# Attention over 64-token sets on eight cores: keys and queries projected for four tiles at once, with another order of the steps

## Chip, cores and metric

The kernel runs on all eight NeuronCores of one Trainium2 chip, each with an eighth of the batch and the same program. The metric is the device time of the slowest core in microseconds, for one execution.

## What is computed

512 sets of 64 tokens with 128 features; 8 heads of 32 features, softmax over the 64 tokens of a set, a residual product and a relu, all in fp32. Cut to what matters:

```python
Q = einsum('bnd,hdk->bhnk', x, W_Q); K = ... W_K; V = ... W_V     # x: 512 x 64 x 128
scores = einsum('bhnk,bhmk->bhnm', Q, K) * 32 ** -0.5
ctx = einsum('bhnm,bhmk->bhnk', softmax(scores), V).reshape(512, 64, 256)
return relu(ctx + x @ W_res)
```

## The kernel before

A core has 4096 tokens, 32 tiles of 128 (two sets each), worked on in 16 *pairs* of tiles, q = 0 to 15 (`LAST` is 15). x comes transposed (features on the partitions). Each fp32 operand of a projection is split into a rounded part (`x_hi`, `w_hi`) and the rest (`x_lo`, `w_lo`), both fp32r, and a projection is the sum of three products (`three_products`, line 273; its matmul is line 280).

The work of one pair goes through these stages:

- **Keys and queries** (TensorE, lines 283 and 300): for each of two chunks of 128 output features three products with w stationary and the pair's 256 columns of x moving, into `kq_banks` (keys in the first bank, queries in the second). ScalarE copies them to `kT` and `qT` (lines 436, 440), two buffers each, used in turn by the pairs.
- **Scores** (TensorE, `first_scores` and `second_scores`, 32 small products each, line 317), into `score_banks`, of which there is one set. VectorE takes the maxima (line 552), subtracts them (`shift`, line 561), and turns 32x32 blocks (line 576); ScalarE takes the exponentials (`exp`, line 468). For pairs 0 to 13 (`DMA_PAIRS`) DMAs then carry the blocks to the partitions where they are wanted: 16 for every two pairs, ten from the queue of SyncE and six issued by GpSimd (line 167, `move_blocks`). Pairs 14 and 15 are transposed on TensorE instead (line 356) and ScalarE's exp reads that (line 474).
- **V and residual** (`project_vr`, TensorE): for each tile three products with x stationary and 512 columns of w moving, into `vr_banks`. ScalarE's `copy_vr` takes V out in four copies (line 457, into one of four `v_blocks`, which hold zeros and a column of ones beside V) and the residual in one (line 459, into one of four `res_sb`).
- **Weighted sum** (`attend`, TensorE, 64 small products, line 376), into `ctx_banks`. The column of ones gives the sums of the softmax. VectorE's `context` takes the reciprocal of them (line 581) and scales (line 587), GpSimd adds the residual (`add_residual`, line 249), ScalarE takes the relu (`finish`, line 483), SyncE stores four tiles at a time (line 177).

Every engine runs a hand-written order over steps s = 0 to 16. Pair s is scored in step s; pair s - 5 (`LAG`) is attended. In the steady steps 5 to 14 the orders are:

- TensorE: attend(s-5), first_scores(s), project_keys(s+1), second_scores(s), project_queries(s+1), project_vr(s-1). In steps 0 to 4: both halves of the scores, keys, queries, VR, with some products of zeros (`keep_busy`, line 386) in step 0.
- VectorE: context(s-5), maxima(s), shift(s), turn_blocks(s), rounding of x for pair s+4 (line 615).
- ScalarE: copy_vr(s-2), exp(s-1), finish(s-6), copy_keys(s+1), copy_queries(s+1).
- GpSimd: add_residual(s-5); in even steps then its six DMA issues, which wait for exp(s-1); then the rest of x for pair s+4 (`rest_x`, line 232).
- SyncE: in even steps its ten DMA issues, then the store.

The waits that matter around the change: attend(q) waits for `scaled` of pair q-1, since `ctx_banks` is single. project_vr(q) waits for `vr_copied` of pair q-1. first_scores(q) waits for `queries_copied` of its own queries and for `scores_shifted` of pair q-1. copy_vr(q) overwrites ring buffers of pair q-4:

```python
if q >= V_RING:
    act.wait_ge(attended, 2 * (q - V_RING) + 2)
    act.wait_ge(added, q - R_RING + 1)
```

Waits in a step hold back whatever stands behind them on the same engine.

## Time and profile before

| | |
|---|---|
| time, median of 3 runs | 110.42 us (109.27 to 111.21) |
| time of the profiled execution | 110.56 us |
| its span on the slowest core (core 3) | 108.8 us |
| spans of the other cores | 106.3 to 108.5 us |
| granted TensorE clock, mean of a core | 0.983 to 0.990 of full |
| busy: TensorE, VectorE, ScalarE, GpSimd | 90%, 72%, 71%, 53% of the span |

The profile shows the slowest core. Its times start at the first instruction; the time of an execution is 1.8 us longer than the span. A matmul's duration in the timeline overlaps the next one's, so the pace of a run of products is read from start to start; other engines' instructions overlap by about 0.1 us where they don't depend on each other.

### The profile page before, as it was taken

What the parts mean: (1) busy time and instruction counts of PE and PEld (TensorE: products, weight loads), DVE (VectorE), ACT (ScalarE), POOL (GpSimd) and SP (SyncE); (2) the same over time, 40 slices, a digit from 0 to 9 for tenths busy, and PEclk for the clock granted to TensorE, in tenths of its full rate; (3) what the DMA queues carried; (4) which work ended last, traced back from release to release, by engine and by line L of the source; (5) the groups of instructions that cost most, each with busy time, mean ns of one, the idle gap of its engine ahead of it and who ended that gap; (6) DMA issues with size and microseconds to landing.
All of it is one profiled execution on the core that took longest, in us unless ns stands there. A gap on an engine that the chain in (4) does not pass through costs nothing.

```text
span 108.8 us, 5320 instructions; the slowest of 8 cores (106.3 to 108.8 us)
## 1 busy us (share of the span) xinstructions
PE 97.8 (90%) x2370; PEld 78.7 (72%) x2370; DVE 78.1 (72%) x101; ACT 77.7 (71%) x151; POOL 58.1 (53%) x92
## 2 busy tenths in 40 slices
PE   5799999999999999999999999999999979988300
PEld 2176868879788787878787878888888857867200
DVE  0560689898896888888897979797969650926930
ACT  4104165989889597979797979798888885994521
POOL 7701983277249339733974298429540954405800
PEclk9999999999999999999999999999999999999995
DMA  2789700027317412736273527273737272612391
GB/s 65 236 165 219 282 3 0 6 72 219 91 43 224 113 31 76 213 85 223 72 240 86 199 62 227 55 219 81 225 96 216 57 222 73 214 34 73 127 333 55
DMA packets 10135, 14.50 MB, mean 133 GB/s; under 512 B 2080, under 2 KB 6688, under 8 KB 9984
## 3 DMA queue, kind: packets, MB, share of 16 engines
q1 hardware_dynamic: 8480, 11.15, 34.1%
q0 software_dynamic: 1344, 2.76, 9.8%
q8 instruction: 18, 0.29, 1.1%
q10 hardware_dynamic: 288, 0.26, 0.7%
q14 instruction: 5, 0.04, 0.1%
HBM read 2.62 MB, written 4.19 MB: 63 GB/s over the span
## 4 chain that ended last, share of the span: by engine, by line
PE 82%; DVE 6%; issue 4%; DMA 3%; ACT 2%
PE kq_banks L280 25%; PE vr_banks L280 21%; PE score_banks L317 18%; PE ctx_banks L376 12%; PE ctx_banks L386 3%; DMA w_in<-w_t 3%; PE kq_banks L376 2%; ACT v_blocks L457 1%; DVE context_sb L587 1%; DVE shifted L567 1%; DVE w_hi L535 1%; DVE row_max L552 1%; PE score_banks L356 1%; ACT res_sb L459 1%; DVE inv_sum L581 0%
## 5 line engine op out<-in xcount | busy, mean ns | idle before, releaser
L457 ACT ACTIVATE v_blocks<-vr_banks 64x256 f32<-64x256 f32 x64 | 24.5, 383 | 11.6 <-PE vr_banks L280 11.0
L552 DVE TENSOR_REDUCE row_max<-score_banks 128x16 f32<-128x1024 f32 x16 | 19.6, 1224 | 13.2 <-PE score_banks L317 13.2
L249 POOL TENSOR_TENSOR out_sb<-res_sb,context_sb 128x512 f32<-128x512 f32 x15 | 19.2, 1285 | 14.6 <-DVE context_sb L587 14.3
L232 POOL TENSOR_TENSOR x_lo<-x_in,x_hi 128x256 fp32r<-128x256 f32 x15 | 11.0, 736 | 25.6 <-DVE x_hi L615 19.9
L167 POOL DMA_DIRECT2D probs_t<-probs x42 | 20.9, 505 | 3.3 <-ACT probs L468 3.3
L317 PE MATMUL score_banks<-kT,qT 32*64 32x64 f32 x1024 | 22.2, 223 | 0.5
L317 PEld LDWEIGHTS score_banks<-kT,qT 32*64 32x64 f32 x1024 | 17.8, 132 | 6.0 <-ACT qT L440 2.0
L280 PE MATMUL kq_banks<-x_hi,w_lo 128*128 128x256 f32 x60 | 20.4, 340 | 0.7 <-DVE w_lo L537 0.7
L376 PEld LDWEIGHTS ctx_banks<-v_blocks,probs_t 128*32 128x32 f32 x896 | 13.8, 110 | 7.6 <-issue 7.6
L376 PE MATMUL ctx_banks<-v_blocks,probs_t 128*32 128x66 f32 x896 | 16.1, 222 | 3.2 <-issue 3.2
L576 DVE STREAM_TRANSPOSE turned<-shifted 128x1024 f32<-128x1024 f32 x14 | 17.4, 1246 | 0.5
L280 PE MATMUL kq_banks<-x_lo,w_hi 128*128 128x256 f32 x60 | 17.6, 292 | 0.0
L561 DVE TENSOR_TENSOR shifted<-score_banks,row_max 128x1024 f32<-128x1024 f32 x14 | 17.1, 1224 | 0.5
L280 PE MATMUL kq_banks<-x_hi,w_hi 128*128 128x256 f32 x60 | 17.4, 290 | 0.0
L468 ACT ACTIVATE probs<-turned 128x1024 f32<-128x1024 f32 x14 | 14.7, 1050 | 0.7 <-DVE turned L576 0.7
L280 PEld LDWEIGHTS kq_banks<-x_hi,w_lo 128*128 128x128 f32 x60 | 11.8, 197 | 3.5 <-DVE w_lo L537 1.6
L280 PE MATMUL vr_banks<-w_lo,x_hi 128*128 128x512 f32 x32 | 12.8, 401 | 0.6 <-ACT res_sb L459 0.6
L440 ACT ACTIVATE qT<-kq_banks 128x512 f32<-128x512 f32 x15 | 9.0, 599 | 5.6 <-PE kq_banks L280 5.5
L280 PE MATMUL vr_banks<-w_hi,x_lo 128*128 128x512 f32 x32 | 12.6, 394 | 0.0
L280 PE MATMUL vr_banks<-w_hi,x_hi 128*128 128x512 f32 x32 | 12.5, 390 | 0.0
L280 PEld LDWEIGHTS kq_banks<-x_lo,w_hi 128*128 128x128 f32 x60 | 11.8, 197 | 0.1
L280 PEld LDWEIGHTS kq_banks<-x_hi,w_hi 128*128 128x128 f32 x60 | 11.9, 198 | 0.0
(51 smaller groups left out, 109.2 us busy)
## 6 DMA issues: line engine op xcount, KB each, us to landing
probs_t<-probs SPq DMA_DIRECT2D x70, 64.0 KB, 2.4
out<-out_sb SPq DMA_DIRECT2D x7, 512.0 KB, 3.2
probs_t<-probs POOLq DMA_DIRECT2D x42, 64.0 KB, 2.3
x_in<-x_t SPq DMA_DIRECT2D x1, 1024.0 KB, 10.8
x_in<-x_t SPq DMA_DIRECT2D x1, 512.0 KB, 8.7
w_in<-w_t SPq DMA_DIRECT2D x2, 128.0 KB, 3.1
x_in<-x_t SPq DMA_DIRECT2D x1, 256.0 KB, 4.3
w_in<-w_t SPq DMA_DIRECT2D x1, 256.0 KB, 6.2
```

The lines of the kernel that those rows point to most:

```text
L167: eng.dma_start(probs_t[g % P_RING][to:to + BLOCK, n, :, :, :].rearrange("p u hp k -> p (u hp k)"), probs[g % 2][BLOCK * n:BLOCK * n + BLO ...
L232: nc.gpsimd.tensor_tensor(x_lo[:, c], x_in[:, c], x_hi[:, c].bitcast(fp32), ALU.subtract).then_inc(x_split, 1)
L249: nc.gpsimd.tensor_tensor(out_sb[i][:, u, :], res_sb[q % R_RING][:, :, :], context_sb[q % C_RING][:, :, :], ALU.add).then_inc(added, 1)
L280: last = nc.tensor.matmul(psum, stationary, moving, start=(n == 0), stop=(n == 2))
L317: last = nc.tensor.matmul(score[j][N * b:N * b + N, u, 2 * c + i, :], qT[q % 2][rows, c, tok], kT[q % 2][rows, c, tok], start=True, stop=True)
L376: last = nc.tensor.matmul(ctx_of(q)[BLOCK * n:BLOCK * n + BLOCK, u].rearrange("p (j hp) e -> p j hp e", j=2)[:, :, hp, :], probs_t[q // 2 ...
L440: nc.scalar.activation(qT[q % 2][:, :, :], query_psum(q), ACT.Copy).then_inc(queries_copied, 1)
L457: nc.scalar.activation(v_blocks[q % V_RING][64 * j:64 * j + 64, :, b, :, j, 0:ATT], v[:, :, j, :, :], ACT.Copy)
L468: nc.scalar.activation(probs[q // 2 % 2][:, :, u, :].rearrange("p c u k -> p c (u k)"), turned[q % 2][:, :, :], ACT.Exp, scale=SCALE).then ...
L552: nc.vector.tensor_reduce(out=row_max[q % 2][:, :], in_=score_banks[:, :].rearrange("p (h k) -> p h k", k=N), axis=AX.X, op=ALU.max).then_ ...
L561: last = nc.vector.tensor_tensor(shifted[q % 2][:, :].rearrange("p (kh h k) -> p h kh k", kh=2, h=2 * H), score_banks[:, :].rearrange("p ( ...
L576: nc.vector.transpose(turned[q % 2][:, :, :].rearrange("p c q -> p (c q)"), shifted[q % 2][:, :]).then_inc(turns_made, 1)
```

## The change

- Keys and queries of pairs 2 and 3, 4 and 5, and so on are made together, in products with 512 moving columns: group g holds pairs 2g and 2g+1. Pairs 0 and 1 are made as before. `qT` and `kT` get twice the columns, a group's keys fill both banks of `kq_banks`, and so do its queries. TensorE makes the keys of group s/2 + 1 in even step s and the queries of the same group in the odd step that follows; ScalarE copies 128x1024 in each (`copy_group_keys`, `copy_group_queries`). The queries wait for the copy of the keys, the next group's keys for the copy of the queries.
- TensorE's steady step becomes first_scores(s), attend(s-5), second_scores(s), the group's product, project_vr(s-1). Three of the fillers of step 0 go.
- VectorE does context(s-5) behind shift(s) and ahead of turn_blocks(s). Rounding x runs five pairs ahead and not four.
- GpSimd issues its DMAs ahead of the adds in a step. It clears two of the four V buffers at the start and two after splitting weights.
- The tail: pair 14's V and residual go to `kq_banks`, made in step 14; pair 15's go to `vr_banks` in step 15, and wait for the copy of pair 13; the weighted sum of pair 13 goes to `vr_banks`, that of pair 15 to `kq_banks`, and that of pair 12 stands ahead of the transposes of pair 15.

The ring sizes, `LAG` and the waits of `copy_vr` are not touched. The diff, cut to its core:

```diff
-        qT = [sb(f"qT{i}", [128, CHUNKS, PAIR]) for i in range(2)]
-        kT = [sb(f"kT{i}", [128, CHUNKS, PAIR]) for i in range(2)]
+        qT = [sb(f"qT{i}", [128, CHUNKS, 2 * PAIR]) for i in range(2)]
+        kT = [sb(f"kT{i}", [128, CHUNKS, 2 * PAIR]) for i in range(2)]
...
+        group_psum = kq_banks[:, :].rearrange("p (c n) -> p c n", c=CHUNKS)
+        def group_columns(g):
+            return slice(2 * g * PAIR, 2 * (g + 1) * PAIR)
+        def query_copies(q):
+            return q + 1 if q < 2 else q // 2 + 2
+        def vr_psum(q):
+            return (kq_banks if q == LAST - 1 else vr_banks)[:, :].rearrange("p (u n) -> p u n", u=2)
...
         def ctx_of(q):
-            banks = kq_banks if q in (LAST - 3, LAST - 1) else ctx_banks
+            banks = {LAST - 2: vr_banks, LAST: kq_banks}.get(q, ctx_banks)
...
             def step(s):                                    # GpSimd
+                if s % 2 == 0 and s - 1 in DMA_PAIRS:
+                    pool.wait_ge(exped, s)
+                    move_blocks(pool, (s - 1) // 2, POOL_BLOCKS, pool_moved)
                 for q in CTX_PAIRS.get(s, []):
                     if q < LAST:
                         add_residual(q)
-                if s % 2 == 0 and s - 1 in DMA_PAIRS:
-                    pool.wait_ge(exped, s)
-                    move_blocks(pool, (s - 1) // 2, POOL_BLOCKS, pool_moved)
-                if s + 4 < PAIRS:
-                    rest_x(s + 4)
-
-            set_zeros()
+                if s == 0:
+                    rest_x(4)
+                if s + 5 < PAIRS:
+                    rest_x(s + 5)
+
+            set_zeros(v_blocks[:2])
             rest_x(1)
             rest_x(2)
+            rest_x(3)
             split_vr_weights()
+            set_zeros(v_blocks[2:])
             set_ones()
-            rest_x(3)
...
+            def project_group_keys(g):                      # TensorE
+                pe.wait_ge(x_split, 2 * g + 1)
+                if g == 1:
+                    pe.wait_ge(first_keys_copied, 1)
+                    pe.wait_ge(queries_copied, 1)
+                else:
+                    pe.wait_ge(queries_copied, query_copies(2 * g - 1))
+                for c in range(CHUNKS):
+                    last = three_products(group_psum[:, c, :], slice(c * 128, c * 128 + 128), group_columns(g), False)
+                last.then_inc(keys_projected, 1)
+            def project_group_queries(g):
+                pe.wait_ge(group_keys_copied, g)
...
             def project_vr(q):
...
+                elif q == LAST - 1:
+                    pe.wait_ge(queries_copied, query_copies(LAST))
+                elif q == LAST:
+                    pe.wait_ge(vr_copied, q - 1)
                 else:
                     pe.wait_ge(vr_copied, q)
...
             def step(s):
-                if s < LAG:
+                if s < LAST:
                     first_scores(s)
+                    if s >= LAG:
+                        attend(s - LAG)
                     second_scores(s)
                     if s == 0:
                         keep_busy(3)
-                    project_keys(s + 1)
-                    project_queries(s + 1)
-                    if s == 0:
-                        keep_busy(3)
-                    else:
+                        project_keys(1)
+                        project_queries(1)
+                    if s < LAST - 1:
+                        project_group(s)
+                    if s > 0:
                         project_vr(s - 1)
+                    if s == LAST - 1:
+                        project_vr(s)
...
+                elif s == LAST:
                     first_scores(s)
+                    attend(LAST - 5)
+                    project_vr(LAST)
                     attend(LAST - 4)
                     second_scores(s)
                     transpose(LAST - 1)
                 else:
-                    project_vr(LAST)
+                    attend(LAST - 3)
                     transpose(LAST)
-                    for q in (LAST - 3, LAST - 2, LAST - 1, LAST):
+                    for q in (LAST - 2, LAST - 1, LAST):
                         attend(q)
...
+            def copy_group_queries(g):                      # ScalarE
+                act.wait_ge(queries_projected, g + 2)
+                nc.scalar.activation(qT[g % 2][:, :, :], group_psum, ACT.Copy).then_inc(queries_copied, 1)
...
-                if 1 <= s < LAST:
-                    copy_keys(s + 1)
-                    copy_queries(s + 1)
+                if s % 2 == 0 and 2 <= s < LAST - 1:
+                    copy_group_keys(s // 2 + 1)
+                elif s % 2 == 1 and s < LAST - 1:
+                    copy_group_queries(s // 2 + 1)
...
             def step(s):                                    # VectorE
-                for q in CTX_PAIRS.get(s, []):
-                    context(q)
+                if s == LAST:
+                    context(LAST - 5)
+                    context(LAST - 4)
                 maxima(s)
                 shift(s)
+                if LAG <= s < LAST:
+                    context(s - LAG)
                 if s in DMA_PAIRS:
                     turn_blocks(s)
```

## Rows read from the trace of the kernel before

**Rows 1.** Cores: us from first to last instruction, mean granted TensorE clock
```profile
core 3: 108.8 us, clock 0.986
```

**Rows 2.** Page, part 1: TensorE busy us, share of the span, instructions
```profile
PE 97.8 (90%) x2370; PEld 78.7 (72%) x2370; DVE 78.1 (72%) x101; ACT 77.7 (71%) x151; POOL 58.1 (53%) x92
```

**Rows 3.** Chain that ended last: start us, us, what released the next piece
```profile
16.09 1.62 PE kq_banks L280 x12
17.71 1.39 PE vr_banks L280 x6
...
20.50 1.62 PE kq_banks L280 x12
...
59.86 1.07 PE ctx_banks L376 x64
60.93 0.62 PE score_banks L317 x32
61.55 0.91 PE kq_banks L280 x6
62.46 0.62 PE score_banks L317 x32
63.08 0.91 PE kq_banks L280 x6
63.99 1.39 PE vr_banks L280 x6
...
84.48 0.62 PE score_banks L317 x32
...
101.57 3.17 issue
104.73 0.26 PE ctx_banks L376
```

**Rows 4.** Timeline of TensorE, one step: start us, us, line, instruction, count
```profile
63.23 0.28 PE L280 MATMUL kq_banks<-x_lo,w_hi 128*128 128x256 f32 x1
...
63.83 0.40 PE L280 MATMUL vr_banks<-w_lo,x_hi 128*128 128x512 f32 x1
64.06 0.40 PE L280 MATMUL vr_banks<-w_hi,x_lo 128*128 128x512 f32 x1
```

**Rows 5.** Timeline of VectorE, one step from 63 us
```profile
63.15 1.22 DVE L552 TENSOR_REDUCE row_max<-score_banks 128x16 f32<-128x1024 f32 x1 [0.67 <-PE score_banks L317]
64.41 1.22 DVE L561 TENSOR_TENSOR shifted<-score_banks,row_max 128x1024 f32<-128x1024 f32 x1
...
66.83 0.25 DVE L615 CAST x_hi<-x_in 128x256 fp32r<-128x256 f32 x1
67.00 0.25 DVE L581 RECIPROCAL inv_sum<-ctx_banks 128x16 f32<-128x16 f32 x1
67.29 0.69 DVE L587 TENSOR_TENSOR context_sb<-ctx_banks,inv_sum 128x512 f32<-128x512 f32 x1
```

**Rows 6.** Timeline of ScalarE, one step from 65 us
```profile
65.41 1.57 ACT L457 ACTIVATE v_blocks<-vr_banks 64x256 f32<-64x256 f32 x4 [0.79 <-PE vr_banks L280]
67.00 0.60 ACT L459 ACTIVATE res_sb<-vr_banks 128x512 f32<-128x512 f32 x1
67.49 1.05 ACT L468 ACTIVATE probs<-turned 128x1024 f32<-128x1024 f32 x1
68.44 0.62 ACT L483 ACTIVATE out_sb<-out_sb 128x512 f32<-128x512 f32 x1
```

**Rows 7.** Timeline of GpSimd: at the start, and from 62 us
```profile
10.57 1.41 POOL L232 TENSOR_TENSOR x_lo<-x_in,x_hi 128x256 fp32r<-128x256 f32 x2 [5.68 <-ACT x_hi L444]
...
62.56 1.29 POOL L249 TENSOR_TENSOR out_sb<-res_sb,context_sb 128x512 f32<-128x512 f32 x1 [0.15 <-DVE context_sb L587]
63.78 2.96 POOL L167 DMA_DIRECT2D probs_t<-probs  x6
...
68.12 1.29 POOL L249 TENSOR_TENSOR out_sb<-res_sb,context_sb 128x512 f32<-128x512 f32 x1 [0.21 <-DVE context_sb L587]
```

More of the change, by code:

```diff
@@ L212, in in_turn, with set_zeros @@
                 pool.wait_ge(pool_steps, count)
-            def set_zeros():
-                for v in v_blocks:
+            def set_zeros(buffers):
+                for v in buffers:
                     in_turn(nc.gpsimd.memset(v[:, :, :, :, :, :], 0.0))
@@ L306, in project_queries, with project_group @@
                 last.then_inc(queries_projected, 1)
+            def project_group_keys(g):
[10 more added lines that the diff above has]
+                pe.wait_ge(group_keys_copied, g)
+                for c in range(CHUNKS):
+                    last = three_products(group_psum[:, c, :], slice(F + c * 128, F + c * 128 + 128),
+                                          group_columns(g), False)
+                last.then_inc(queries_projected, 1)
+            def project_group(s):
+                if s % 2 == 0:
+                    project_group_keys(s // 2 + 1)
+                else:
+                    project_group_queries(s // 2 + 1)
             def score_rows(q, i):
@@ L342, in project_vr @@
                 for u in range(2):
-                    last = three_products(vr_psum[:, u, :], slice(2 * F, 4 * F),
+                    last = three_products(vr_psum(q)[:, u, :], slice(2 * F, 4 * F),
                                           slice(q * PAIR + u * TILE, q * PAIR + u * TILE + TILE), True)
@@ L349, in transpose @@
                 if q == LAST - 1:
-                    pe.wait_ge(queries_copied, PAIRS)
+                    pe.wait_ge(vr_copied, q + 1)
                     pe.wait_ge(constants, 1)
@@ L365, in attend @@
                     wait_moved(pe, q // 2)
-                if 1 <= q < LAST - 3:
-                    pe.wait_ge(scaled, q)
-                elif q == LAST - 3:
-                    pe.wait_ge(exped, LAST)
-                elif q > LAST - 3:
-                    pe.wait_ge(scaled, q - 1)
+                if q == LAST - 2:
+                    pe.wait_ge(vr_copied, PAIRS)
+                elif 1 <= q < LAST:
+                    pe.wait_ge(scaled, q if q < LAST - 1 else q - 1)
                 for u in range(2):
@@ L433, in copy_keys, with copy_group_keys @@
                 act.wait_ge(keys_projected, q + 1)
[L434 to L436 removed]
+                nc.scalar.activation(kT[0][:, :, columns(q)], key_psum(q), ACT.Copy)
             def copy_queries(q):
                 act.wait_ge(queries_projected, q + 1)
[L440 removed]
+                nc.scalar.activation(qT[0][:, :, columns(q)], query_psum(q), ACT.Copy).then_inc(queries_copied, 1)
+            def copy_group_keys(g):
+                act.wait_ge(keys_projected, g + 2)
+                if g >= 2:
+                    act.wait_ge(scored, 2 * g - 2)
+                nc.scalar.activation(kT[g % 2][:, :, :], group_psum, ACT.Copy).then_inc(group_keys_copied, 1)
+            def copy_group_queries(g):
+                act.wait_ge(queries_projected, g + 2)
+                nc.scalar.activation(qT[g % 2][:, :, :], group_psum, ACT.Copy).then_inc(queries_copied, 1)
             def round_x(q):
@@ L458, in copy_vr @@
                                              v[:, :, j, :, :], ACT.Copy)
-                nc.scalar.activation(res_sb[q % R_RING][:, :, :], vr_psum[:, :, F:2 * F],
+                nc.scalar.activation(res_sb[q % R_RING][:, :, :], vr_psum(q)[:, :, F:2 * F],
                                      ACT.Copy).then_inc(vr_copied, 1)
@@ L493, in step @@
                 if s == LAST:
+                    copy_vr(LAST - 1)
                     for q in CTX_PAIRS[s - 1]:
                         finish(q)
-                    copy_vr(LAST - 1)
+                    copy_vr(LAST)
                 if s - 1 in DMA_PAIRS:
@@ L519, in _ @@
             finish(LAST - 5)
-            copy_vr(LAST)
             exp_turned_by_pe(LAST)
@@ L547, in copy_first_keys @@
                 dve.wait_ge(keys_projected, 1)
-                nc.vector.tensor_copy(kT[0][:, :, :], key_psum(0)).then_inc(first_keys_copied, 1)
+                nc.vector.tensor_copy(kT[0][:, :, columns(0)], key_psum(0)).then_inc(first_keys_copied, 1)
             def maxima(q):
```

39 lines of the change are left out of this document (12 added, 27 removed).

## The prediction

> **What bounds the kernel now.** I read four views in this order: the cores, the busy shares, the chain that ended last, and then the timelines of one steady step for each engine. The slowest core had nearly the full clock and the others, by the table, end within 2.5 us of it, so there is one story for all [rows 1]. TensorE is busy 90% of the span [rows 2]. The chain says that this is the bound and not only a high share: between 32 and 87 us it holds nothing but TensorE work, ten steps of attend 1.07, first scores 0.62, keys 0.91, second scores 0.62, queries 0.91 and VR 1.39, a period of 5.51 us [rows 3]. Everything else has slack there, but not much. VectorE's six instructions fill 4.8 us of it [rows 5]; ScalarE starts a step's VR copies at 65.41 and would, with keys and queries, be through some 4.7 us later [rows 6].
>
> One slack matters below. I call T(s) the moment when TensorE leaves second_scores(s): T(10) is 63.08 [rows 3]. I call c(s) the moment when ScalarE starts copy_vr(s-2) in its step s. copy_vr(q) waits for `added` of pair q-4 (line 453), because it overwrites that pair's `res_sb`. In the kernel before, the add for copy_vr(9) runs from 62.56 to 63.85 and the copy starts at 65.41, when its product is ready [rows 6, 7]: a wait that costs nothing, with 1.56 us to spare.
>
> **The projections.** Inside a run, products of 256 columns follow each other every 0.12 us (63.23 to 63.83 is five), products of 512 every 0.23 [rows 4]. So twelve of 256 take 1.43 us and six of 512 take 1.39: a product that is twice as wide takes twice as long, and the width gains 0.04 us a step. The rest of the gain is in the order. The early step has one run of 18 products, 1.62 + 1.39 = 3.01 us, against 12 x 0.119 + 6 x 0.232 = 2.82 by spacing, so entering and leaving a run costs 0.19. The steady step has two runs (keys; queries and VR), 3.21 us, which is 2.82 + 2 x 0.19 [rows 3, 4]. After the change there is one run of twelve products of 512: 12 x 0.232 + 0.19 = 2.97. TensorE's own step is then 0.62 + 1.07 + 0.62 + 2.97 = 5.28 us, 0.23 less than 5.51.
>
> **The order on VectorE.** context(s-5) moves from ahead of maxima(s) to behind shift(s). The maximum starts 0.07 after T, the shift ends at 65.63, T + 2.55, and reciprocal and scaling take 0.98 from start to end [rows 5], so `scaled` comes at T(s) + 3.53. The next attend waits for it and is followed by the second scores: T(s+1) is T(s) + 3.57 + 1.07 + 0.62 = T(s) + 5.26. That loop alone nearly equals TensorE's 5.28. If nothing else waited, the step would be 5.28.
>
> **What is queued behind the moved context.** The add on GpSimd starts 0.14 after the scaling ends and takes 1.29 [rows 5, 7]. So in an odd step `added` comes at T(s) + 3.53 + 1.43, say T(s) + 5.0, whereas the VR product that copy_vr wants ends at T(s) + 3.0. The copy that had 1.56 us to spare is now 2 us late: c(s+1) = T(s) + 5.0.
>
> In an even step it is worse, because the six DMA issues now stand ahead of the add on GpSimd. They wait for exp(s-1), which ScalarE does only behind copy_vr(s-2). From c(s): copies to exp start 2.08 (65.41 to 67.49), exp 1.05, the issues 2.96, the add 1.29, with 0.12 of handing over: `added` at c(s) + 7.5, so c(s+1) = c(s) + 7.5 for even s [rows 6, 7]. Before, the add stood first and the issues followed it (62.56, then 63.78), and nobody waited for these issues.
>
> What waits for ScalarE in an odd step: behind copy_vr (2.08), exp (0.95 to the next start) and the relu (0.52) comes copy_group_queries, and first_scores(s+1) waits for it. No row shows a 128x1024 Copy from PSUM. It can't be less than the one 128x512 part it replaces (0.6), nor more than two (1.2); I take the exp row of the same 128x1024, 1.05 [rows 6]. So the scores of the next even step start at c(s) + 4.6, and T(s+1) = c(s) + 4.6 + 0.62 + 1.07 + 0.62 = c(s) + 6.9. TensorE also stands before VR, which waits for `vr_copied` at c(s) + 2.2.
>
> The circle over four steps: c(even) to c(odd) 7.5, to T(even) 6.9, to T(odd) 5.28, to c(even) 5.0. That is 24.7 us for four steps, **6.17 us a step in place of 5.51**. A shorter circle on ScalarE and GpSimd alone, 7.5 + 4.5 for two steps, gives 6.0, so the result does not hang on one term.
>
> The Trainium skill (SBUF — State Buffer, section "SBUF: two separate sides") says that a copy on VectorE from SBUF to SBUF in fp32 locks GpSimd out of their shared port, so that it can't write DMA descriptors meanwhile. Here six issues take 2.96 us beside a VectorE that does one cast of 0.25 us in every step [rows 5, 7]; by the rule a group caught by it would pay up to 0.25, five groups 1.3 us more.
>
> **Start.** The V buffers cleared in parts let GpSimd come sooner to the x_lo of pair 3, which the first product over two pairs needs; GpSimd idled 5.68 us there for the rounding of x anyway [rows 7], so I give it nothing. If that cover were gone, two of the four buffers' clearing would be late by some us for the first VR copies only, which is inside the bounds below. Early steps have one run of products already: their period of 4.41 (16.09 to 20.50) becomes 4.37 [rows 3]. Step 0 gets one group product of 1.39 more and loses three fillers of 0.66 us. Steps 1 to 4 then gain 0.2 at most, and step 5 gains the split run. T(5), 35.55 before (T(14) of 85.10 less nine steps), comes at about 35.2. Bounds: 34.8 to 36.
>
> **Steady.** One parity: c(6) = 35.2 + 5.0 = 40.2, c(7) = 47.7, T(8) = 54.6, T(9) = 59.9, c(10) = 64.9, c(11) = 72.4, T(12) = 79.3, T(13) = 84.6, c(14) = 89.6. The other: c(8) = c(7) + 4.5 (ScalarE free again) = 52.2, c(9) = 59.7, T(10) = 66.6 (63.08 before), T(11) = 71.9, c(12) = 76.9, c(13) = 84.4, T(14) = 91.3, against 85.10 before [rows 3]: **+6.2 us**. (The split of x one pair further ahead adds no instruction to a step.)
>
> **Tail.** c(15) = 89.6 + 7.5 = 97.1. Then in a row: copy_vr(13) 2.2, VR(15) 1.5 (now in vr_banks, so behind that copy), attend(11) 1.07, reciprocal and scaling 1.0, add 1.43, copy_vr(15) 2.1 (attend(13) waits for it, in vr_banks), exp of pair 14 1.0, relu 0.5, exp of pair 15 1.05, attend(15) 1.05: 110.1. In the kernel before the last attend stands still for 3.17 us ahead of its last product, with no releaser [rows 3]. Nothing in the change removes that or keeps it for sure; bounds 0 and 3.17. I take 2.0, nearer the row, because the last attends now have more waits between them in which whatever is late can arrive. By the skill (Runtime: NRT & Kernel Launch, section "Instruction fetch mechanics") instructions come in blocks of 256. The change drops 84 products with their weight loads and three fillers, so by that rule a block would end inside the last attend instead of at its end and the stall would stay. Behind the last product the kernel before takes 108.8 - 104.99 = 3.8 us, which the change leaves alone [rows 1, 3]. End: 110.1 + 2.0 + 3.8 = 115.9 us of span. The profiled execution took 110.56 for 108.8 of span, 0.14 above the median of the three runs, so 1.7 us lie around it: **about 117.5 us**.
>
> **Rivals.**
> 1. *The adds hold nobody up.* If `added` were always there when VR is projected, the step would be 5.28 for nine steps: T(14) = 82.7, the span 108.8 - 2.4 = 106.4, the time 108.1, faster by 2.1%. For it: all engines have room in 5.28 by their sums. Against it: the add would have to end by T(s) + 3.0, and its operand is only there at T(s) + 3.53. Chance 0.06.
> 2. *Only half of the wait comes.* If the issues didn't delay the adds (exp done long before), c(s+1) = T(s) + 5.0 in both parities and T(s+2) = c(s+1) + 6.9: 11.9 for two steps, 5.95 a step, T(14) near 88.8. With a tail 2 us shorter for the same reason and the stall gone that is 111 to 115; the middle 113. Against it: exp stands behind the copies that wait. Chance 0.16, of which a third ends under 112.6, within 2%.
> 3. *The stretched tail and the pauses cost more.* TensorE pauses of 2 to 3 us (VR(6), VR(15)) where the kernel before has one, its last, and a mean clock of 0.986 [rows 1, 3]. If the clock fell to half for some 3.5 us of products (those of VR(6), VR(15) and the tail behind it), that is 3.5 us more: 121. Chance 0.13.
> 4. *As computed*, 114.5 to 119. Chance 0.65.
>
> Two per cent is about what a measurement of this kernel can tell from no change. Faster by over 2% has 0.05, within 2% 0.08 (the rest of rival 1, a third of rival 2, and a little of 4), slower 0.87. The range goes from 112.5, the low half of rival 2, to 121.
>
> **What would show it.** Period of the second scores near 6.2 us and alternating (about 6.9 and 5.3); ScalarE idle ahead of v_blocks with the add on GpSimd as the releaser; TensorE idle ahead of vr_banks (released by res_sb) and ahead of the scores (released by qT); products of 512 columns 0.23 us apart in kq_banks; GpSimd's issues ahead of its add in even steps. I am wrong if v_blocks still waits for TensorE only, if the period is under 5.5, or if the steps hold and the end is gained in the tail.

## The result, and the profile after

The changed kernel takes 124.88 us (median of 4 runs, 123.76 to 127.14) where the kernel before took 110.55 us beside it: a ratio of 1.137, interval 1.129 to 1.146. It is slower, as forecast, but by 14.3 us where 7 were forecast, and outside the range. Medians in this document are over all executions; a ratio and its interval leave out those in which some cores ran behind the others at a lower clock, and where too few are left no ratio is given. The profiled execution took 124.31 us; the cores differ much more than before:

The cores of the changed kernel with the shortest and the longest span, and two lines of its page (busy time; granted clock in 40 slices):

```profile
core 5: 116.3 us, clock 0.981
...
core 7: 122.0 us, clock 0.924
```
```profile
PE 100.2 (82%) x2283; PEld 77.2 (63%) x2283; DVE 78.3 (64%) x101; ACT 76.2 (62%) x137; POOL 58.4 (48%) x92
...
PEclk9999999999999999558999999996899859999965
```

TensorE is busy 82% of the span in place of 90% [rows 2], and in slices 17 and 18 (49 to 55 us), 28 (from 82 us) and 33 (from 98 us) its clock is far from full. I read core 5 first, because it shows the waits almost alone.

ScalarE and GpSimd on core 5 of the changed kernel, two steps and the start of the next (timelines: start us, us, line, instruction, count, idle before and its releaser):

```profile
62.67 1.57 ACT L500 ACTIVATE v_blocks<-vr_banks 64x256 f32<-64x256 f32 x4 [0.29 <-POOL out_sb L263]
...
70.46 1.57 ACT L500 ACTIVATE v_blocks<-vr_banks 64x256 f32<-64x256 f32 x4 [3.00 <-POOL out_sb L263]
72.05 0.60 ACT L502 ACTIVATE res_sb<-vr_banks 128x512 f32<-128x512 f32 x1
...
75.32 1.57 ACT L500 ACTIVATE v_blocks<-vr_banks 64x256 f32<-64x256 f32 x4 [0.30 <-POOL out_sb L263]
...
83.11 1.57 ACT L500 ACTIVATE v_blocks<-vr_banks 64x256 f32<-64x256 f32 x4 [3.00 <-POOL out_sb L263]
```
```profile
66.10 2.95 POOL L181 DMA_DIRECT2D probs_t<-probs  x6 [2.57 <-ACT probs L511]
69.06 1.28 POOL L263 TENSOR_TENSOR out_sb<-res_sb,context_sb 128x512 f32<-128x512 f32 x1
...
73.93 1.28 POOL L263 TENSOR_TENSOR out_sb<-res_sb,context_sb 128x512 f32<-128x512 f32 x1 [2.60 <-DVE context_sb L632]
```

The order of before [rows 6, 7] is turned round. The DMA issues end at 69.05, the add at 70.34, and ScalarE's copies start at 70.46, after 3.00 us of idling for which the add (out_sb) is the releaser. From 62.67 to 70.46 it is 7.79 us, which the prediction had as 7.5; from 70.46 to 75.32, 4.86 (foreseen 4.5 by ScalarE alone, 5.0 by the other loop); to 83.11 again 7.79. Two steps take 12.65 us, 6.33 a step against a forecast of 6.17 and 5.51 before.

TensorE on the same core, the instructions that had to wait in steps 10 to 14:

```profile
62.43 0.69 PE L354 MATMUL score_banks<-kT,qT 32*64 32x64 f32 x32 [0.38 <-ACT qT L483]
...
72.69 0.50 PE L298 MATMUL vr_banks<-w_lo,x_hi 128*128 128x512 f32 x1 [0.95 <-ACT res_sb L502]
...
75.08 0.69 PE L354 MATMUL score_banks<-kT,qT 32*64 32x64 f32 x32 [0.72 <-ACT qT L483]
...
85.35 0.50 PE L298 MATMUL vr_banks<-w_lo,x_hi 128*128 128x512 f32 x1 [0.94 <-ACT res_sb L502]
...
87.73 0.69 PE L354 MATMUL score_banks<-kT,qT 32*64 32x64 f32 x32 [0.72 <-ACT qT L483]
```

These are the two waits that were forecast: V and residual behind `vr_copied` (0.95) and the scores of even steps behind `queries_copied` (0.72). Core 5's span of 116.3 us is near the 115.9 of the prediction, in part by luck: its maxima of step 5 start at 32.75, 2.5 us sooner than computed, and it takes 83.5 us from there in place of 80.7. Were all cores like it, the time would have been in the range; but the slowest sets it.

Core 7, TensorE, the same list for steps 10 to 12, and two places where its clock was down, from the chain that ended last, with the wait ahead of the first:

```profile
65.24 0.57 PE L354 MATMUL score_banks<-kT,qT 32*64 32x64 f32 x22
67.16 0.39 PE L354 MATMUL score_banks<-kT,qT 32*64 32x64 f32 x10 [1.35 <-issue]
...
72.16 0.34 PE L354 MATMUL score_banks<-kT,qT 32*64 32x64 f32 x8
74.09 0.58 PE L354 MATMUL score_banks<-kT,qT 32*64 32x64 f32 x24 [1.58 <-issue]
...
78.24 1.09 PE L414 MATMUL ctx_banks<-v_blocks,probs_t 128*32 128x66 f32 x59
81.50 0.31 PE L414 MATMUL ctx_banks<-v_blocks,probs_t 128*32 128x66 f32 x5 [2.17 <-issue]
```
```profile
47.53 0.50 PE L298 MATMUL vr_banks<-w_lo,x_hi 128*128 128x512 f32 x1 [2.23 <-ACT res_sb L502]
```
```profile
49.91 1.13 PE score_banks L354 x32
51.05 1.92 PE ctx_banks L414 x64
52.96 1.11 PE score_banks L354 x32
...
82.44 2.38 PE kq_banks L298 x6
84.81 2.18 PE vr_banks L298 x6
```

In the middle of the second scores, and in the middle of a weighted sum, where no semaphore is waited for, TensorE stands still for 1.35, 1.58 and 2.17 us, and the view names no releaser (issue). The kernel before had one such gap on each core, in its tail, of 2.3 to 3.2 us (the slowest core's is the 3.17 of [rows 3]), and one of 0.72 us in a steady step of core 7. Here core 7 has 6.4 us of them and core 5 has 1.6; in the steady steps it is 0.9 to 5.5 us over the cores. The clock falls as well, to its lower level: scores, weighted sum and scores take 1.13 + 1.92 + 1.11 = 4.16 us from 49.91 on, where they take 2.31 at full clock [rows 3], and the two runs from 82.44 on 4.56 in place of 2.97. That is 1.85 and 1.6 us more. Only the second of these follows a gap (the 2.17 us that end at 81.50). The first lies ahead of every gap of core 7; what stands before it is a wait of 2.23 us for the copies of the V buffers (`res_sb`).

### The profile page after: what moved, and what is told of

It reads as the page before. It is cut to its first block, busy times and chain, and to the rows that moved or that the text cites. A ratio compares the mean times of both kernels' runs of the same rounds, so it can differ in the third digit from the quotient of the medians.

```text
span 122.0 us, 5117 instructions; the slowest of 8 cores (116.3 to 122.0 us)
## 1 busy us (share of the span) xinstructions
PE 100.2 (82%) x2283; PEld 77.2 (63%) x2283; DVE 78.3 (64%) x101; ACT 76.2 (62%) x137; POOL 58.4 (48%) x92
## 4 chain that ended last, share of the span: by engine, by line
PE 42%; ACT 18%; DVE 16%; POOL 11%; issue 10%; ACTq 0%; POOLq 0%
PE score_banks L354 12%; PE kq_banks L298 10%; PE vr_banks L298 9%; PE ctx_banks L414 7%; ACT v_blocks L500 7%; POOL out_sb L263 6%; DVE row_max L597 5%; POOL probs_t L181 5%; DVE shifted L606 4%; PE ctx_banks L424 3%; ACT probs L511 3%; ACT res_sb L502 3%; DVE context_sb L632 2%; ACT probs_t L517 2%; ACT qT L483 2%
## 5 line engine op out<-in xcount | busy, mean ns | idle before, releaser
L500 ACT ACTIVATE v_blocks<-vr_banks 64x256 f32<-64x256 f32 x60 | 23.0, 384 | 24.6 <-POOL out_sb L263 22.8
L597 DVE TENSOR_REDUCE row_max<-score_banks 128x16 f32<-128x1024 f32 x16 | 19.6, 1223 | 23.9 <-PE score_banks L354 23.9
L181 POOL DMA_DIRECT2D probs_t<-probs x42 | 20.9, 505 | 18.8 <-ACT probs L511 18.6
L354 PE MATMUL score_banks<-kT,qT 32*64 32x64 f32 x1024 | 23.6, 229 | 4.9 <-issue 2.9
L354 PEld LDWEIGHTS score_banks<-kT,qT 32*64 32x64 f32 x1024 | 18.8, 137 | 13.1 <-issue 6.2
L298 PE MATMUL kq_banks<-x_hi,w_lo 128*128 128x512 f32 (+1 forms) x32 | 14.5, 452 | 0.0
L298 PE MATMUL kq_banks<-x_hi,w_hi 128*128 128x512 f32 (+1 forms) x32 | 12.8, 399 | 0.0
L298 PE MATMUL kq_banks<-x_lo,w_hi 128*128 128x512 f32 (+1 forms) x32 | 12.7, 397 | 0.0
L298 PEld LDWEIGHTS vr_banks<-w_lo,x_hi 128*128 128x128 f32 x30 | 6.1, 203 | 8.2 <-ACT res_sb L502 7.0
L479 ACT ACTIVATE kT<-kq_banks 128x1024 f32<-128x1024 f32 x7 | 7.2, 1023 | 6.0 <-PE kq_banks L298 5.9
L632 DVE TENSOR_TENSOR context_sb<-ctx_banks,inv_sum 128x512 f32<-128x512 f32 x14 | 9.7, 691 | 0.5
L526 ACT ACTIVATE out_sb<-out_sb 128x512 f32<-128x512 f32 x15 | 9.3, 628 | 0.8 <-POOL out_sb L263 0.8
```

The source lines that it names most:

```text
L181: eng.dma_start(probs_t[g % P_RING][to:to + BLOCK, n, :, :, :].rearrange("p u hp k -> p (u hp k)"), probs[g % 2][BLOCK * n:BLOCK * n + BLO ...
L298: last = nc.tensor.matmul(psum, stationary, moving, start=(n == 0), stop=(n == 2))
L354: last = nc.tensor.matmul(score[j][N * b:N * b + N, u, 2 * c + i, :], qT[q // 2 % 2][rows, c, tok], kT[q // 2 % 2][rows, c, tok], start=Tr ...
L500: nc.scalar.activation(v_blocks[q % V_RING][64 * j:64 * j + 64, :, b, :, j, 0:ATT], v[:, :, j, :, :], ACT.Copy)
L597: nc.vector.tensor_reduce(out=row_max[q % 2][:, :], in_=score_banks[:, :].rearrange("p (h k) -> p h k", k=N), axis=AX.X, op=ALU.max).then_ ...
L632: nc.vector.tensor_tensor(context_sb[q % C_RING][:, :, :].rearrange("p u (h k) -> p u h k", h=H), ctx_of(q)[:, :, :, 0:ATT], inv_sum[q % 2 ...
```

## What the gaps are

Counting products to the end of each gap gives the same numbers on every core and in nearly every kernel. Windows from 0 to the end of each gap (busy us and, in brackets, the number of products and of weight loads), core 7 of the changed kernel, and the tail's gap of the kernel before:

```profile
0.00:67.16 67.16, 60.17 (x1232) 45.27 (x1233) 47.44 (x58) 43.89 (x77) 36.05 (x63) 0.95 0.41 120
0.00:74.09 74.09, 65.52 (x1357) 49.49 (x1358) 52.62 (x64) 47.68 (x83) 41.01 (x71) 0.95 0.41 119
0.00:81.50 81.50, 70.76 (x1485) 53.64 (x1485) 57.08 (x69) 52.74 (x92) 42.30 (x72) 0.96 0.41 118
0.00:116.23 116.23, 99.40 (x2244) 76.55 (x2245) 76.24 (x95) 74.73 (x134) 57.99 (x92) 0.94 0.38 113
```
```profile
0.00:104.73 104.73, 97.58 (x2369) 78.59 (x2369) 77.06 (x98) 77.30 (x150) 58.15 (x92) 1.00 0.46 133
```

1232, 1357, 1485, 2244: distances of 125 and 128, and then 759, six times 126.5. In the kernel before it is 2369 of 2370. So a gap always lies at the end of a block of some 126.5 products with their weight loads, 253 instructions and a few waits. By the Trainium skill (Runtime: NRT & Kernel Launch, section "Instruction fetch mechanics") each engine gets its instructions in blocks of 256 (16 KiB), which a DMA queue of its own fetches while it works; 253 instructions and a few waits agree with the 256.

The traces also show an instruction queue. On the page of the changed kernel it has 17 packets of 16 KB each:

```profile
q8 instruction: 17, 0.28, 1.0%
```

On the eight cores of the changed kernel there are 23 gaps, and each of them ends 1.1 to 1.6 us after such a packet has landed. On core 7 packets land at 65.64, 72.74, 79.95 and 114.72, and TensorE goes on at 67.16, 74.09, 81.50 and 116.23. The gap in the tail of the kernel before does the same (on core 3 landing at 103.22, going on at 104.73).

My second theory, against the one that the prediction rests on, was therefore: **waits** (copies behind the adds) make part of the loss, and **supply** (TensorE uses instructions up faster than they come) the rest. The rival of the supply theory was that gaps belong to places of the program, to the wide products over four tiles, or to the DMA traffic; the fixed distance to the packets speaks for supply.

## The experiments

All ratios are to the kernel before, timed on the same chip beside each.

**1. Five buffers.** The changed kernel with one line changed:

```diff
-    V_RING, R_RING, C_RING, P_RING, O_RING = 4, 4, 4, 3, 3
+    V_RING, R_RING, C_RING, P_RING, O_RING = 5, 5, 4, 3, 3
```

> The changed kernel with five V buffers and five residual buffers in place of four (V_RING, R_RING = 5), nothing else. copy_vr(q) then waits for the add of pair q-5, one step earlier, which is long done. Wait theory (the copies stand behind the adds): ScalarE's idle time ahead of v_blocks released by out_sb falls from 24.0 us to about 0, the period of the second scores falls to 5.3 us, and the time to 105 to 109 us, below the kernel before. Supply theory (TensorE's own unreleased gaps, 6.4 us on the slowest core, cost most and come whenever scores, weighted sum and scores stand close together): they stay or grow since the pace is faster, and the time stays over 111 us.

Measured: 116.57 us, 1.054 (1.047 to 1.062). ScalarE's waits for the adds fall from 24.0 us to 1.6, on the core of the profile, and up to the first gap the maxima start every 5.35 us (35.61, 40.96, 46.31, 51.65). So the waits were there, and with what follows from them they cost 8.3 us. But the time stayed over 111: every core now has 2.6 to 5.0 us of gaps in the steady steps, at 1105, 1232, 1357 and 1485. Both theories have their part.

**2 to 4. One order undone, then both.**

```diff
             def step(s):                       # GpSimd (2 and 4)
+                for q in CTX_PAIRS.get(s, []):
+                    if q < LAST:
+                        add_residual(q)
                 if s % 2 == 0 and s - 1 in DMA_PAIRS:
                     pool.wait_ge(exped, s)
                     move_blocks(pool, (s - 1) // 2, POOL_BLOCKS, pool_moved)
-                for q in CTX_PAIRS.get(s, []):
-                    if q < LAST:
-                        add_residual(q)
...
             def step(s):                       # VectorE (3 and 4)
+                if LAG <= s < LAST:
+                    context(s - LAG)
                 maxima(s)
                 shift(s)
-                if LAG <= s < LAST:
-                    context(s - LAG)
```

> The changed kernel with GpSimd's adds ahead of its DMA issues again; VectorE's and TensorE's new order stay. Wait theory: added comes at T(s) + 5.0 in both parities, 11.9 us for two steps, so the period is 5.95 us where the least disturbed cores of the changed kernel have 6.2, and the time falls by 2 to 3 us, to about 122 us. If only the DMA issues ahead of the adds were the cause, the time would fall to that of the kernel before, 110 us.

> The changed kernel with VectorE's context ahead of the maxima again; GpSimd's new order stays. Wait theory: odd steps don't wait any more, but the even ones do, by the loop copies, exp, issues, add (7.5 us) and copies, exp, relu, queries (4.5 us): 12.0 us for two steps, so about 6.0 a step and 121 to 123 us. If only the place of the context were the cause, 110 us or less.

> The changed kernel with both orders undone: GpSimd's adds ahead of its issues and VectorE's context ahead of the maxima. The projections over four tiles, the weighted sum between the halves of the scores and the new tail stay. Wait theory: neither parity waits, period 5.3 us, time 105 to 109 us, as with five buffers; ScalarE waits for out_sb under 1 us in the steady steps. Supply theory: over 111 us.

Measured: adds first 120.53 us (1.092, 1.085 to 1.099), context first 122.27 (1.110, 1.103 to 1.118), both 115.25 (1.042, 1.035 to 1.050). Each alone gives back 2.6 to 4.4 us and both together 9.6: they are two loops over the same copies, and whichever is left binds. That is what the loops of the prediction say (5.95 and 6.0 us a step with one left); ahead of the first gap two steps take 11.9 us with the adds first, as computed, and 12.4 with the context first, where 12.0 were. The expectation of 105 to 109 with both undone failed, by the gaps.

**5 and 6. Where the gap of the tail belongs.** The kernel before with eight small products of zeros more in step 0, and with two of its fillers less:

```diff
                     if s == 0:
                         keep_busy(3)
+                        pad(8)      # 8 products, 128x64, into ctx_banks
...
                     if s == 0:
-                        keep_busy(3)
+                        keep_busy(1)
```

> The kernel before with eight small products of zeros (64 columns) more in step 0, which cost 0.5 us at most and are not used. Supply theory (TensorE's unreleased gaps lie at the ends of blocks of instructions, at fixed counts of products from the start of the program): the gap of the tail stays at product 2369 of the program, so it comes eight or nine products ahead of the end of the last weighted sum and not ahead of its last one, and stays 2 to 3 us. Rival (the gap belongs to the last product of the program, or to the end of the weighted sum): it stays ahead of the last product, now number 2378.

> The kernel before with one filler in place of three behind the keys and queries of step 0: two products fewer. Supply theory: the block that ends ahead of the last product now reaches past the end of the program, so the gap of 2.3 to 3.2 us in the tail disappears on every core, and the time falls by about 2.5 us, to 108 us. Rival: the gap stays ahead of the last product and the time is the same within 0.5 us.

TensorE's last weighted sum with the eight products more, core 0, and the count up to the gap:

```profile
98.81 1.02 PE L376 MATMUL ctx_banks<-v_blocks,probs_t 128*32 128x66 f32 x55
100.43 0.36 PE L376 MATMUL ctx_banks<-v_blocks,probs_t 128*32 128x66 f32 x9 [0.60 <-issue]
```
```profile
0.00:100.43 100.43, 95.70 (x2369) 77.33 (x2370) 75.79 (x97) 75.85 (x147) 57.04 (x92) 1.00 0.46 134
```

The gap stays at 2369, and so it now has nine products behind it (55 and 9) and not one. The rival, a gap of the last product, is out. Its length fell to between 0.6 and 1.2 us on seven cores (2.30 on the eighth), which I did not expect. With two products fewer it is gone on all eight cores, as expected (four of them show one of 0.3 to 0.4 us a block earlier), and yet the time is 109.8 us, 0.998 (0.995 to 1.001): no gain that can be told from none. Last row of the chain, and the last store, of that kernel (core 4):

```profile
102.86 0.42 ACT out_sb L488
```
```profile
out<-out_sb ACTq DMA_DIRECT2D x1, 128.0 KB, 3.8
```

From the maxima of step 14 to the start of the last relu it is now 19.3 to 19.6 us over the cores, before 20.7 to 21.3, so the relu comes 1.1 to 2.0 us sooner and not the whole gap. And the last store, of 128 KB, then takes 3.4 to 4.1 us from issue to landing in place of 1.7 to 2.2; the stores of 512 KB take what they took. What the missing gap gives back, the last store takes. Why it takes longer is not shown.

**7 and 8. Another place for the block over step 9.** Both start from kernel 4. One puts seven small products of zeros more into step 0 (`pad(7)`), the other moves one call:

```diff
                     first_scores(s)
                     if s >= LAG:
                         attend(s - LAG)
+                    if s == 9:
+                        project_group(s)
                     second_scores(s)
...
-                    if s < LAST - 1:
+                    if s < LAST - 1 and s != 9:
                         project_group(s)
```

> The changed kernel with both orders undone, and seven small products of zeros more in step 0. Without them the gaps come at products 1105, 1232, 1357 and 1485; the block from 978 to 1105 lies exactly over first scores, weighted sum and second scores of step 9, 128 products in 2.4 us. With them it begins between the group's product and V and residual, and takes 3.7 us. Supply theory (a block that is used up in 2.4 us is what starves TensorE): the first gap gets shorter by about 1 us or goes, the ones behind it too, and the time falls by 2 us or more. Rival (each block costs its gap wherever it lies): the same number of gaps, the same time.

> The changed kernel with both orders undone, and in step 9 alone the group's product (queries) ahead of the second scores, not behind them. The block of 128 products from 978 to 1105 then takes 3.9 us in place of 2.4. It costs about 1.1 us once, as the first scores of step 10 then wait for the shift. Supply theory: the gaps at 1105 and behind it (4 to 5 us on a core) go or shrink by more than half, and the time falls by 2 us or more. Rival (gaps have to do with the steps or with the DMA traffic of that time): no change or 1 us slower.

Measured: 115.32 (1.046, 1.041 to 1.052) and 117.99 (1.074, 1.067 to 1.080). Both expectations failed. In the second the gap at 1105 is gone, or 0.5 us at most, but one of 1.5 to 1.8 us at 1232 comes in its stead on every core and others follow: relieving one block did not end the shortage. In the first the counts (1104, 1230, 1356) stay and so does the sum, 2.8 to 5.1 us a core against 2.0 to 5.5 in kernel 4. So it is not one dense block alone that starves TensorE. That the shortage is carried from block to block is my reading of this, not shown by it.

**9 and 10. What brings the gaps: order or wide products.** Kernel 4 with TensorE's old order, products over four tiles kept:

```diff
+                    if s >= LAG:
+                        attend(s - LAG)
                     first_scores(s)
-                    if s >= LAG:
-                        attend(s - LAG)
+                    if LAG <= s < LAST - 1:
+                        project_group(s)
                     second_scores(s)
...
-                    if s < LAST - 1:
+                    if s < LAG:
                         project_group(s)
```

> The changed kernel with both orders undone and TensorE's old order too: weighted sum ahead of the first scores, the group's product (still 512 columns for four tiles) between the halves. Groups, tail and the V buffers stay as changed. Supply theory (128 products in 2.4 us, scores, weighted sum and scores with nothing wide between them, starve TensorE): the unreleased gaps of the steady steps (5 us on a core) vanish; the period is 5.5 us, as TensorE has two runs of wide products again; time 109 to 111 us. Rival (the products over four tiles themselves bring the gaps): gaps as before it, 115 us.

and the kernel before with that one piece of the change:

```diff
                 elif s < LAST:
-                    attend(s - LAG)
                     first_scores(s)
-                    project_keys(s + 1)
+                    attend(s - LAG)
                     second_scores(s)
+                    project_keys(s + 1)
                     project_queries(s + 1)
```

> The kernel before with one thing of the change: the weighted sum between the halves of the scores, then keys, queries, V and residual (256-column products, two tiles). Supply theory: TensorE's own step falls to 5.3 us, but gaps with no releaser of 1 to 2 us appear in the steady steps, at distances of 126 or 127 products, and the time is not under 109 us, rather 110 to 114. Rival (the gaps come from the group products): no gaps, period 5.3 us, 107 to 108 us.

Measured: kernel 9 111.0 us, 1.012 (1.009 to 1.016); kernel 10 1.060 (1.049 to 1.071), with a median of 118.94 us. TensorE from 40 to 90 us in kernel 9 and in kernel 4 (busy and, in brackets, count), kernel 9 on its slowest core, kernel 4 on its core with the shortest span, both of 108.8 or 108.9 us, and one gap of kernel 10:

```profile
40.00:90.00 50.00, 49.40 (x1249) 37.55 (x1241) 40.51 (x49) 39.18 (x69) 29.63 (x45) 1.00 0.51 145
```
```profile
40.00:90.00 50.00, 45.57 (x1206) 36.20 (x1208) 37.95 (x46) 38.32 (x69) 27.44 (x42) 1.00 0.47 137
```
```profile
45.48 0.33 PE L317 MATMUL score_banks<-kT,qT 32*64 32x64 f32 x4 [1.84 <-issue]
```

With the old order TensorE is busy 49.4 of 50 us with 1249 products and has no gap in the steady steps on any core; with the new order it gets only 1206 through in the same time although its own step is shorter. The kernel before, with nothing but the weighted sum moved between the halves, gets the gaps (3.7 to 7.0 us a core in the steady steps, at 851, 979, 1103, 1736 and 1863), though its products are of 256 columns. So the order brings them and the wide products don't. The mean pace isn't it either: the changed kernel takes 6.33 us a step and has gaps, the kernel before takes 5.51 and has none in steady steps but the one of 0.72 us. The order is what was to save TensorE 0.2 us a step.

**11. Whether traffic holds the blocks up.** Kernel 4 with DMAs of probabilities that move 32x32 elements of one tile (4 KB) and not 64 KB. Its weighted sums are of other numbers, since most of the probabilities stay ones, which GpSimd writes at the start.

```diff
-                eng.dma_start(probs_t[g % P_RING][to:to + BLOCK, n, :, :, :].rearrange("p u hp k -> p (u hp k)"),
-                              probs[g % 2][BLOCK * n:BLOCK * n + BLOCK, c, :, :].rearrange(
-                                  "p u k -> p (u k)")).then_inc(done[g % 2], 16)
+                eng.dma_start(probs_t[g % P_RING][to:to + BLOCK, n, 0, 0, :],
+                              probs[g % 2][BLOCK * n:BLOCK * n + BLOCK, c, 0, 0:BLOCK]).then_inc(done[g % 2], 16)
...
             set_zeros(v_blocks[:2])
+            for p in probs_t:
+                in_turn(nc.gpsimd.memset(p[:, :, :, :, :], 1.0))
```

> The changed kernel with both orders undone, and each of the DMAs that carry the blocks of probabilities moves 4 KB (32x32 of one tile) in place of 64 KB; the buffers hold ones elsewhere, so the weighted sums are of other numbers. Same number of DMAs and waits. If traffic of these DMAs (9.9 of 14.5 MB of the core) is what holds the instruction blocks up, the steady gaps vanish and the time falls by 4 us or more, to 111 us. If the pace of TensorE alone starves it, gaps and time stay within 1 us of 115.

Measured: 120.15 us, 117.13 to 124.43, not faster than kernel 4, and so not within 1 us of it as the other side of the expectation had it. Its core moves 7.6 MB in place of 14.5. The first maxima start at 10.4 to 11.9 us in place of 9.0 to 10.3, which can be the writing of the ones; the rest of the longer time is not explained. The gaps are where they were (1105, 1232, 1359, 1485), 2.6 to 5.0 us a core in the steady steps. The bytes of these DMAs are not the cause; their number was not changed, so that is not excluded.

**12. The other order alone.** The kernel before with GpSimd's issues ahead of the adds (the diff of kernel 2 turned round), the smallest test of the wait theory:

> The kernel before with one thing of the change: GpSimd's six DMA issues ahead of the adds of the step. Wait theory: in even steps added comes 7.5 us behind the start of ScalarE's copies, the next step's copies wait for it, and ScalarE's own 4.7 us follow: 12.2 us for two steps in place of 11.0, from step 6 on, so the time rises by about 5 us, to 115 to 116; ScalarE idles ahead of v_blocks with out_sb as releaser for 10 us in sum. Rival (this order alone is harmless, the adds have 1.5 us of slack): 110 to 111.

Measured: 118.9 us, 1.074 (1.065 to 1.084). Core 4, GpSimd and ScalarE:

```profile
65.91 2.96 POOL L167 DMA_DIRECT2D probs_t<-probs  x6 [2.33 <-ACT probs L468]
68.89 1.30 POOL L249 TENSOR_TENSOR out_sb<-res_sb,context_sb 128x512 f32<-128x512 f32 x1
```
```profile
62.49 1.56 ACT L457 ACTIVATE v_blocks<-vr_banks 64x256 f32<-64x256 f32 x4
...
70.30 1.57 ACT L457 ACTIVATE v_blocks<-vr_banks 64x256 f32<-64x256 f32 x4 [3.19 <-POOL out_sb L249]
...
74.80 1.57 ACT L457 ACTIVATE v_blocks<-vr_banks 64x256 f32<-64x256 f32 x4
```

62.49 to 70.30 is 7.81, to 74.80 another 4.50: 12.3 us for two steps, forecast 12.2. It has the gap of the kernel before, in the tail, and no other. The maxima of step 14 start 4.6 us later than before (89.78 against 85.17), as foreseen; the 3 us more than expected come in the tail, where TensorE waits 3.4 us for the copies of pair 13. An order of two lines on the least busy engine costs 7%.

**13. Waits without gaps, a test that failed.** The changed kernel with TensorE's old order and the rest as it is (the diff of kernel 9 on the changed kernel):

> The changed kernel with TensorE's old order alone (weighted sum ahead of the first scores, the group's product between the halves); VectorE's context stays behind the shift and GpSimd's issues ahead of the adds, so the waits stay. If waits and supply gaps are two separate costs: no unreleased gaps in the steady steps, ScalarE still waits over 20 us for out_sb, steps of 6.1 to 6.3 us, and the time falls from 124.9 to 116 to 119 us, what was predicted for the waits alone. If the gaps only fill time that the waits would cost anyway: 123 us or more.

Measured: 140.3 us, 138.87 to 141.58. Part of the chain, core 4:

```profile
55.08 1.14 PE ctx_banks L414 x64
56.22 0.62 PE score_banks L354 x32
56.84 1.58 PE kq_banks L298 x6
58.43 0.67 PE score_banks L354 x32
...
59.12 1.24 DVE row_max L599
...
60.38 1.23 DVE shifted L608
...
61.80 0.70 DVE context_sb L634
...
62.63 1.14 PE ctx_banks L414 x64
```

I had overlooked a loop. With the context behind the shift, the weighted sum waits for it, and now everything of the step stands behind the weighted sum: weighted sum 1.14, scores 0.62, group 1.58, scores 0.67, maxima 1.26, shift 1.22, reciprocal and scaling 0.9, with the handing over 7.55 us from 55.08 to 62.63. It says nothing on the question it was made for. Nor does the old order keep every core free of gaps here: cores 5 and 6 have 2.1 and 1.6 us of them, at the counts 1358 and 1485, the other six none in the steady steps. It does show that VectorE's new place of the context needs TensorE's new order: taken apart, they cost more than either.

## Why the prediction was wrong in size

- *The projections.* Right. Products of 512 columns in kq_banks follow each other every 0.23 us, and the step without waits is 5.35 us with five buffers where 5.28 were computed.
- *The order on VectorE.* Right: odd steps on core 5 take 5.35 us from scores to scores, and undoing it alone gives 2.6 us back.
- *What is queued behind the moved context.* Right. Both loops are in the trace at 7.79 and 4.86 us (7.5 and 5.0 forecast, with 6.9 and 5.28 on TensorE), 6.33 us a step against 6.17, and both orders undone give 9.6 us back. Kernel 12 shows the even loop by itself.
- *Start.* Off by 2.5 us. The working took T(5) from core 3 of the kernel before, whose start was the slowest; the same core 5 had its maxima of step 5 at 33.93 there and has them at 32.75 now, a gain of 1.2 where 0.4 was computed.
- *Steady.* Near: from the maxima of step 5 to those of step 14 core 5 takes 57.4 us (32.75 to 90.18), forecast 56.1, before 49.7.
- *Tail, the term for the unreleased gap.* This is the step that failed. The prediction read the 3.17 us of [rows 3] as a thing of the tail, bounded it by 0 and 3.17, took 2.0, and computed the steady steps without any gap and at the full clock. The gap is a shortage at the end of an instruction block, and it can come wherever the instructions are dense. The change makes them dense: first scores, weighted sum and second scores are 128 products in 2.3 us with no wide product between. Measured 6.4 us on core 7 (1.6 to 6.4 over the cores), 5.1 of them in the steady steps and 1.3 in the tail; my upper bound was half of that.
- *Rival 3, the clock.* Seen as possible at 3.5 us with a chance of 0.13, for the products behind the waits of VR(6) and VR(15). It came as described: behind the wait of 2.23 us on core 7, and at VR(15) on core 5, where VR takes 2.70 us and the weighted sum behind it 1.61 in place of 1.5 and 1.07. It also came behind a gap. Behind VR(6) it came on four cores of eight (1, 3, 4 and 7), though all eight had waited 2.2 us there. The mean clock was 0.924 on core 7 and 0.981 on core 5.
- *Tail, the rest.* Too short. From the maxima of step 14 to the end of the last product it is 20.6 us on core 5 and 21.0 on core 7 without their gaps, where 18.8 were computed; on core 5 the 1.7 us of the slow clock just named are most of the difference. The 3.8 us behind the last product, said to be left alone, were 5.1 and 5.0 (4.5 to 6.6 over the cores). The last store alone took 1.8 to 3.9 us over the cores, where it takes 1.7 on core 3 of the kernel before.
- *The sum for core 7,* whose span is 6.1 us above the 115.9: start 2.6 us sooner; from the maxima of step 5 to those of step 14 6.0 more (62.1 against 56.1); up to the last product 1.6 more; behind it 1.2 more. Core 5 has 1.3 of the 6.0 too. Another 2.4 come between the maxima of steps 7 and 9 (16.4 us on core 7, 13.9 on core 5), ahead of every gap of core 7, at the slow clock behind the wait. The last 2.2 come between the maxima of steps 9 and 14 (34.6 and 32.4), where core 7 has 4.0 us more of gaps than core 5 and 1.6 us of slow clock. By this, most of its gaps fell into time in which TensorE would have waited anyway. Around the span lie 2.3 us where 1.7 were taken, and the median is 0.6 above the profiled execution.
- *The DMA issues beside VectorE's cast,* named at up to 1.3 us outside the sum. Six issues take 2.95 us again, before 2.96.
- *Rivals 1 and 2* are out: the adds did hold the copies up, in both parities.

What stays open: how much of the 14.3 us the gaps cost while the waits are in place (core 7 against core 5 says some 2 us with the clock behind them; kernel 13 was to tell and didn't), why three or four blocks in a row come late and then none does for a while, and why the gap in the tail shrank to 0.6 us with eight products more. No version here beats the kernel before by more than its measurement is uncertain.

## What to carry to other kernels

When a piece of work is moved back on one engine, follow it through every ring buffer that its last consumer frees: here the add four pairs behind held the copies of the newest pair, over two engines and a queue of DMA issues, and slack of 1.5 us was all there was. A gap of TensorE without a releaser is to be counted in products from the start of the program before it is put down to a place in it, and its end is to be set beside the packets of the instruction queue. If the counts keep a fixed distance, dense small products are what will bring more of them, and wide products between them are worth more than the fraction of a microsecond that one longer run would save.

## What the runs showed of the hardware that I had not expected

- TensorE stood still for 0.3 to 3.2 us at fixed counts of products, 125 to 128 apart, in steady work, with up to four such gaps in a row 6 to 7 us apart. With 128 small products in 2.3 us it came on every core; with wide products between the halves of the scores (kernel 9) on none until the tail, and in kernel 13 on two of eight. Each gap of the changed kernel ended 1.1 to 1.6 us after a 16 KB packet of the instruction queue had landed.
- Behind gaps and waits of 2 us the granted clock fell to its lower level in the middle of the kernel, after one and the same wait of 2.2 us on four of the eight cores and not on the other four: on core 7 products of 512 columns then started 0.42 us apart (83.33, 83.75) and not 0.23.
- Taking a gap of 2.3 to 3.2 us out of the end of the chain gained nothing that could be measured: the last relu came 1.1 to 2.0 us sooner, and the last store then took 3.4 to 4.1 us and not 1.7 to 2.2.
